# ScalarE's Silu for the shared gate halves, and a fifth C product per slot on GpSimd

## What was changed

The gate of the shared expert was `0.5 x * (1 + tanh(x / 2))`: on ScalarE a tanh, a halved copy and an addition of one per half, and on GpSimd their product. It becomes one Silu per half on ScalarE, both halves behind the decay of n = 7 (they were behind n = 6 and n = 8). GpSimd takes five of a slot's sixteen C products, n = 1, 4, 7, 10 and 13, VectorE eleven; the order in which TensorE sums them follows. The ring of GpSimd's two buffers and VectorE's six is indexed so that five and eleven per slot fit.

```diff
@@ -32,15 +32,15 @@
 RING_H, RING_G, RING_P = 3, 6, 2
 
 
-POOL_N = (1, 5, 9, 13)
+POOL_N = (1, 4, 7, 10, 13)
+PRODUCTS_BEFORE = ((1,), (4, 7), (10,), (13,))
 DVE_N = tuple(n for n in range(NS) if n not in POOL_N)
-ORDER = (0, 2, 3, 1, 4, 6, 7, 5, 8, 10, 11, 9, 12, 14, 15, 13)
+ORDER = (0, 2, 3, 1, 5, 6, 4, 8, 9, 7, 11, 12, 10, 14, 15, 13)
 NV, NP = len(DVE_N), len(POOL_N)
 SKIP_AT, DU_AT = 8, 2
 EXPS_AT, SOFT_AT, LOGS_AT, GAP_AT, CLEAR_AT = (3, 4, 5, 6), 7, 8, (11, 12, 13, 14), 10
 RSTD_AFTER = 1
 BEYOND = 2240
-SWISH_AFTER = 0
 BY_SCALAR = (1, 2)
 
 
...
@@ -50,7 +50,7 @@
 LATE_AT = (0, 0, 0, 1, 1, 2, 2, 3, 3, 5, 5, 6, 6, 6, 6, 6, 6)
 XN_TURN_AT = (12, 9)
 MOMENTS_AT, VARIANCE_AT, OFFSET_AT = (11, 12), (10, 0), (13, 3)
-JOIN_AT, GATE_AT, HT_AT, XN_AT, XNT_AT = 7, (6, 8), 2, (14, 10), (15, 15)
+JOIN_AT, GATE_AT, HT_AT, XN_AT, XNT_AT = 7, 7, 2, (14, 10), (15, 15)
 TAKE_AT, LOGITS_AT, GATED_AT, HIDDEN_AT, STATS_AT, ADD_AT = 2, 5, 4, (9, 13), (8, 1), 15
 
 
...
@@ -651,10 +652,10 @@
                     add_turned(m_du, False, False)
                 if n in POOL_N:
                     pe.wait_ge(gp_ready, i * NP + by_pool(n) + 1)
-                    tile = g_p[:, by_pool(n) % RING_P, :]
+                    tile = g_p[:, (q * NP + by_pool(n)) % RING_P, :]
                 else:
                     pe.wait_ge(g_ready, i * NV + by_vector(n) + 1)
-                    tile = gs[:, (q * NV + by_vector(n)) % RING_G, :]
+                    tile = gs[:, by_vector(n) % RING_G, :]
                 add_turned(tile, m == 0, m == NS - 1).then_inc(ymm_done, 1)
 
             def xn_turn(j, x1_count):
...
@@ -984,10 +985,7 @@
             def gate(fx, c):
                 act.wait_ge(gate_ready, 2 * fx[0] + c + 1)
                 act.wait_ge(h_ready, 1 + 2 * fx[0])
-                f(f_sg[:, c, :], GU[c][:, 0:I], ACT.Tanh, scale=0.5)
-                f(f_g[:, c, :], GU[c][:, 0:I], ACT.Copy, scale=0.5).then_inc(sg_ready, 1)
-                act.wait_ge(sg_ready, 2 * fx[0] + c + 1)
-                f(f_sg[:, c, :], f_sg[:, c, :], ACT.Identity, bias=1.0).then_inc(raised, 1)
+                f(f_sg[:, c, :], GU[c][:, 0:I], ACT.Silu).then_inc(sg_ready, 1)
 
             def hT_copy(fx, c):
                 act.wait_ge(hT_ready, 1 + 2 * fx[0] + c + 1)
...
@@ -1061,12 +1059,9 @@
                     if rows and n == HT_AT:
                         hT_copy(j, 0)
                         hT_copy(j, 1)
-                    if n in GATE_AT:
-                        c = GATE_AT.index(n)
-                        if rows:
-                            gate((j[0] + 1, (q + 1) % TB), c)
-                        elif q == DT - 1:
-                            gate((0, 0), c)
+                    if n == GATE_AT and (rows or q == DT - 1):
+                        for c in range(2):
+                            gate((j[0] + 1, (q + 1) % TB) if rows else (0, 0), c)
                     if rows and n == XN_AT[q > 0]:
                         xn(j, ((b - 1) * 2 + q // 2) * 16)
                     if rows and n == XNT_AT[q > 0]:
...
@@ -1227,15 +1222,14 @@
                         for done, count in (((xin_ready, B * DT),), ((u_ready, B * DT),), ((u_stored, 16 * B), (xd_ready, B)), ((sz_stored, 16 * B),))[gr]:
                             pool.wait_ge(done, count)
                     else:
-                        times_c(*((b, q - 1) if q else (b - 1, DT - 1)), POOL_N[gr])
+                        for n in PRODUCTS_BEFORE[gr]:
+                            times_c(*((b, q - 1) if q else (b - 1, DT - 1)), n)
                     pool.wait_ge(b_loaded[gr], b * 16 + 16)
                     if not (isinstance(b, int) and i == 0):
                         pool.wait_ge(scan_done, (i - 1) * NS + gr * GRP + GRP)
                     part_ = dbu[:, gr * GRP:(gr + 1) * GRP, :]
                     w = m_w[:, 0:1, :].to_broadcast([P, GRP, L])
                     g.tensor_tensor(part_, Bs[:, gr * GRP:(gr + 1) * GRP, :], w, ALU.mult).then_inc(dbu_ready, 1)
-                    if rows and gr == SWISH_AFTER:
-                        swish(((b - 1) * DT + q, q))
                     if rows and q == 1 and gr == RSTD_AFTER:
                         rstd(((b - 1) * DT, 0))
                 if rows and q:
...
@@ -1249,13 +1243,8 @@
                 if not (isinstance(i, int) and i == 0 and at < RING_P):
                     j, m = (i, POOL_N[at - RING_P]) if at >= RING_P else (i - 1, POOL_N[at - RING_P + NP])
                     pool.wait_ge(ymm_done, j * NS + ORDER.index(m) + 1)
-                g.tensor_tensor(g_p[:, at % RING_P, :], h_p[:, at % RING_P, :], Cs[:, n, :], ALU.mult).then_inc(gp_ready, 1)
-
-            def swish(f):
-
-                for c in range(2):
-                    pool.wait_ge(raised, 2 * f[0] + c + 1)
-                    g.tensor_tensor(f_sg[:, c, :], f_sg[:, c, :], f_g[:, c, :], ALU.mult).then_inc(swish_ready, 1)
+                buf = (q * NP + at) % RING_P
+                g.tensor_tensor(g_p[:, buf, :], h_p[:, buf, :], Cs[:, n, :], ALU.mult).then_inc(gp_ready, 1)
 
             def rstd(j):
                 pool.wait_ge(var_ready, j[0] + 1)
...
@@ -1269,15 +1258,10 @@
                     slot(b, q, True)
             first = NT - TB
             for n in POOL_N:
-                if n == POOL_N[SWISH_AFTER + 1]:
-                    swish((first, 0))
                 times_c(B - 1, DT - 1, n)
             for q in range(TB - 1):
                 rstd((first + q, q))
-            swish((first + 1, 1))
             rstd((NT - 1, TB - 1))
-            for f in range(first + 2, NT + 2):
-                swish((f, f % TB))
 
 
             pool.wait_ge(tables_ready, 1)
...
@@ -1426,22 +1410,22 @@
                     i, at = b * DT + q, by_pool(n)
                     if not (isinstance(i, int) and i == 0 and at < RING_P):
                         dve.wait_ge(gp_ready, i * NP + at - RING_P + 1)
-                    to = h_p[:, at % RING_P, :]
+                    to = h_p[:, (q * NP + at) % RING_P, :]
                 v.tensor_tensor_scan(to, h, dbu[:, n, :], 0.0, ALU.mult, ALU.add).then_inc(scan_done, 1)
 
             def times_c(b, q, n):
                 k, i, at = q * NS + n, b * DT + q, by_vector(n)
                 dve.wait_ge(scan_done, b * STEPS + k + 1)
-                if n % GRP == 0:
+                if n == min(m for m in DVE_N if m // GRP == n // GRP):
                     dve.wait_ge(c_loaded[n // GRP], b * 16 + 16)
                 if isinstance(i, int) and i == 0 and at < RING_G:
                     dve.wait_ge(z_turned, TB * (B - 1))
                     dve.wait_ge(dtp_ready, DT * (B if at >= RING_G - 2 else B - 1))
                 else:
 
-                    j, m = (i, DVE_N[at - RING_G]) if at >= RING_G else (i - 1, DVE_N[at - RING_G + NV])
+                    j, m = (i, DVE_N[at - RING_G]) if at >= RING_G else (i - 1, DVE_N[max(a for a in range(NV) if a % RING_G == at)])
                     dve.wait_ge(ymm_done, j * NS + ORDER.index(m) + 1)
-                v.tensor_tensor(gs[:, (q * NV + at) % RING_G, :], HS[k % RING_H][:], Cs[:, n, :], ALU.mult).then_inc(g_ready, 1)
+                v.tensor_tensor(gs[:, at % RING_G, :], HS[k % RING_H][:], Cs[:, n, :], ALU.mult).then_inc(g_ready, 1)
 
             def take_y(b, i, q, copied):
 
...
@@ -1491,7 +1475,7 @@
                 offset(j, f_mv[:, j[1], 0:1], -1.0)
 
             def hidden(f, c):
-                dve.wait_ge(swish_ready, 2 * f[0] + c + 1)
+                dve.wait_ge(sg_ready, 2 * f[0] + c + 1)
                 dve.wait_ge(up_ready, 2 * f[0] + c + 1)
                 dve.wait_ge(hT_ready, 1 + 2 * f[0])
                 v.tensor_tensor(f_h[:, c, :], f_sg[:, c, :], GU[c][:, 0:I], ALU.mult).then_inc(h_ready, 1)
```

More of the change, by code:

```diff
@@ L170, in program @@
         f_sg = sb("f_sg", [P, 2, I])
-        f_g = sb("f_g", [P, 2, I])
+        sb("f_end", [P, 2, I])
         f_h = sb("f_h", [P, 2, I])
@@ L260, in program @@
             xt0_loaded xt1_loaded xt2_loaded xt3_loaded var_ready rstd_ready norm_ready xn_ready xn0_stored xn1_stored xnT_ready xnT_copied lg_ready lg_copied
-            gate_ready up_ready sg_ready raised swish_ready h_ready hT_ready hT_copied down_ready down_added out_stored
+            gate_ready up_ready sg_ready h_ready hT_ready hT_copied down_ready down_added out_stored
             trash_stored rt_max rt_exp rt_mask rt_rank rt_oh rt_table tables_ready
@@ L281, in program @@
          xt0_loaded, xt1_loaded, xt2_loaded, xt3_loaded, var_ready, rstd_ready, norm_ready, xn_ready, xn0_stored, xn1_stored, xnT_ready, xnT_copied, lg_ready,
-         lg_copied, gate_ready, up_ready, sg_ready, raised, swish_ready, h_ready, hT_ready, hT_copied, down_ready, down_added,
+         lg_copied, gate_ready, up_ready, sg_ready, h_ready, hT_ready, hT_copied, down_ready, down_added,
          out_stored, trash_stored, rt_max, rt_exp, rt_mask, rt_rank, rt_oh, rt_table,
-         tables_ready) = [s[n] for n in names[at:at + 44]]
```

(2 more changed lines are left out.)

## The computation

```python
# mixer: hidden_states = ctx, z = layernorm(x)
def step(state, inp):
    d, b, c, u = inp
    dA = jnp.exp(d[..., None] * A)                  # [batch, 512, 16]
    state = state * dA + (d * u)[..., None] * b[:, None, :]
    y = jnp.einsum('bdn,bn->bd', state, c)
    return (state, y)
_, ys = jax.lax.scan(step, state0, (dt_t, B_t, C_t, u_t))
...
y = (y + D * u) * silu(z)
x = x + swapaxes(y, 1, 2)
# feed-forward on x_n = layernorm(x): 16 experts, top 2, and a shared expert of width 704
gu_s = x_n @ shared_gate_up                         # [2048, 1408]
y = experts(x_n) + (silu(gu_s[..., :704]) * gu_s[..., 704:]) @ shared_down
out = x + y
```

## Baseline

| | before |
|---|---|
| time, median of 3 runs | 1036.01 us (1034.84 to 1038.16) |
| span of the profiled execution | 1030.9 us |
| whole span: TensorE, VectorE, GpSimd, ScalarE busy | 87%, 80%, 72%, 51% |
| 350 to 450 us: TensorE, VectorE, GpSimd, ScalarE busy | 94.59, 99.68, 98.85, 64.04 us of 100 |
| 550 to 650 us: the same | 92.24, 58.99, 14.47, 29.20 us of 100 |
| decay, L974 | 256 of 686 ns |
| scan, L1430 | 1215 ns each |
| 300 to 550 us: ScalarE waits with L974 for the C products of L1444 | 82.0 us in 86 waits |

### Its profile

One profiled execution on the slowest core, in us unless ns is written; L12 is line 12 of the kernel. 1 busy time (PEld: TensorE's weight loads), 2 busy tenths in 40 slices (PEclk: granted clock), 3 DMA queues, 4 the chain that ended last, 5 costly groups with the idle time before them and its releaser, 6 DMA issues.

```text
span 1030.9 us, 16676 instructions
## 1 busy us (share of the span) xinstructions
PE 896.9 (87%) x4352; PEld 653.6 (63%) x4353; DVE 823.2 (80%) x1348; ACT 530.8 (51%) x1000; POOL 744.6 (72%) x465
## 2 busy tenths in 40 slices
PE   6787556679999899989999999889999999998993
PEld 2333244556666566656666565659988999897993
DVE  5787899999999899989999616766989979898000
ACT  3767734456665666656665322135544555454551
POOL 1536699889999899989993101148877798787873
PEclk9788666789999999999999989989999999999998
DMA  6467832482228522562210410254767667684433
GB/s 205 152 248 287 341 104 87 158 294 77 70 63 307 181 81 82 208 239 80 82 61 31 155 52 11 91 174 113 225 162 215 179 186 221 156 243 94 79 61 41
DMA packets 70259, 151.94 MB, mean 147 GB/s; under 512 B 7601, under 2 KB 24881, under 8 KB 64578
## 3 DMA queue, kind: packets, MB, share of 16 engines
q1 hardware_dynamic: 59682, 126.78, 35.5%
q0 software_dynamic: 10528, 24.65, 11.9%
HBM read 112.61 MB, written 38.80 MB: 147 GB/s over the span
## 4 chain that ended last, share of the span: by engine, by line
PE 47%; DVE 24%; issue 16%; POOL 5%; DMA 4%; ACT 2%; DVEq 1%; SPq 0%; POOLq 0%; ACTq 0%
PE bank L694 7%; PE bank L798 6%; PE bank L800 6%; PE bank L799 6%; DVE bank L1430 6%; PE bank L713 6%; DVE gs L1444 4%; PE bank L640 4%; PE bank L569 3%; DVE e_gu_lo L1595 2%; DMA m_u<-u_scratch 2%; DVE e_gu_hi L1594 2%; PE bank L787 1%; DVE h_p L1430 1%; PE bank L596 1%
## 5 line engine op out<-in xcount | busy, mean ns | idle before, releaser
L1236 POOL TENSOR_TENSOR dbu<-bcs,m_w 128x2048 f32<-128x2048 f32 x64 | 295.6, 4620 | 20.1 <-DMA u_scratch<-p_u 8.5
L974 ACT ACTIVATE bank<-m_dt,c_a 128x512 f32<-128x512 f32 x256 | 171.7, 686 | 166.4 <-DVE gs L1444 166.2
L1430 DVE TENSOR_TENSOR_SCAN bank<-bank,dbu 128x512 f32<-128x512 f32 x192 | 229.7, 1215 | 11.3 <-issue 6.5
L694 PE MATMUL bank<-ws_gu,f_xnT 128*128 128x352 f32 x576 | 191.3, 473 | 2.0 <-ACT f_hT L996 2.0
L640 PE MATMUL bank<-ident,gs 128*128 128x128 f32 x768 | 132.5, 304 | 52.0 <-DVE gs L1444 44.1
L640 PEld LDWEIGHTS bank<-ident,gs 128*128 128x128 f32 x768 | 96.4, 154 | 105.8 <-DVE gs L1444 82.9
L694 PEld LDWEIGHTS bank<-ws_gu,f_xnT 128*128 128x128 f32 x576 | 106.6, 197 | 49.0 <-issue 5.0
L798 PE MATMUL bank<-e_gu_hi,e_xT_hi 128*128 x376 | 130.0, 346 | 7.1 <-POOL e_xT_lo L1298 5.0
L1444 DVE TENSOR_TENSOR gs<-bank,bcs 128x512 f32<-128x512 f32 x192 | 126.9, 667 | 0.0
L800 PE MATMUL bank<-e_gu_hi,e_xT_lo 128*128 x376 | 121.8, 324 | 0.0
L799 PE MATMUL bank<-e_gu_lo,e_xT_hi 128*128 x376 | 121.8, 324 | 0.0
(11 more groups left out here) (176 smaller groups left out, 1688.2 us busy)
## 6 DMA issues: line engine op xcount, KB each, us to landing
bcs<-bc_scratch SPq DMA_DIRECT2D x32, 1024.0 KB, 9.0
e_gu<-in_wgu SPq DMA_DIRECT2D x16, 1408.0 KB
e_dn<-in_wdn SPq DMA_DIRECT2D x16, 512.0 KB
out_rows<-xt SPq DMA_DIRECT2D x18, 256.0 KB, 2.1
p_x<-in_x SPq DMA_DIRECT2D x4, 1024.0 KB, 6.8
u_scratch<-p_u SPq DMA_DIRECT2D x4, 1024.0 KB, 4.4
silu_z_scratch<-p_sz SPq DMA_DIRECT2D x4, 1024.0 KB, 5.6
dt_scratch<-p_dt SPq DMA_DIRECT2D x4, 1024.0 KB, 4.4
```

The source lines that it names most:

```text
L694: last = mm(dst[:, 0:I], lhs[t], ws_gu[:, t, off:off + I], start=t == 0, stop=t == KH - 1)
L974: f(HS[k % RING_H][:], m_dt[:, q % 2, :], ACT.Exp, scale=c_a[:, q, n:n + 1]).then_inc(exp_done, 1)
L1236: g.tensor_tensor(part_, Bs[:, gr * GRP:(gr + 1) * GRP, :], w, ALU.mult).then_inc(dbu_ready, 1)
L1430: v.tensor_tensor_scan(to, h, dbu[:, n, :], 0.0, ALU.mult, ALU.add).then_inc(scan_done, 1)
```

## A guess before measuring

The prediction took VectorE to bound the scan stage, busy 99.7 of 100 us, with GpSimd close behind. It summed 9.5 - 5 + 3.5 = 8 us less, to 1028 us, with a range of 1021 to 1039 us.

## On the chip

The edit cost 0.74% of the run time.

The kernel got slower: 1045.11 us against 1037.09 us for the kernel before in the same runs, a ratio of 1.0074 with a 95% interval of 1.0042 to 1.0106. The profiled execution spans 1040.3 us against 1030.9 us, 9.4 us more.

A forecast was written before the change was run, and what follows sets the result against it.

The forecast's parts named there:

- saving on VectorE: Scan stage: one C product of 668 ns fewer in each of 16 slots, up to 10.7 us, 9.5 us after overlap.
- stall by table loads: Between exp 7 and exp 8: two 1.28 us loads in each of 13 slots stall some 0.4 us a slot, 5 us.
- 3.5 us won behind the scan: Behind the scan: waits for the first gather and for the experts' first Silu's table load shrink, about 3.5 us.
- the fifth product: GpSimd, per slot: 1.28 us more, two 0.94 us gate products fewer with shared rows; 0.6 us less, just under the slot.
- a way to be slower: Scan slots: loads stall exps 1.3 us in 13 slots, TensorE's late start adds 0.3 us: 21 against 13 us, 1044 us.
- the prediction's own window: From the product freeing exp 6's bank to scan 8: VectorE has 5.6 us of work, ScalarE about 5.5 us, no margin.

The follow-up runs named there:

- the two kernels with the first slot mended: The changed kernel with slot 0's GpSimd products n = 1 and 4 made early: 1033.95 us; the same plus Tanh for the shared expert's Silu: 1028.06 us.
- five kernels of the experiments: Changed kernel with: products early, 1033.95 us; Tanh, 1037.25; both, 1028.06; four GpSimd products and old order, 1066.55; products early plus gate at n = 6, 1044.90.
- the seven kernels: The kernel before (1037.09 us), the changed kernel (1045.11 us) and the five variants of the changed kernel run as experiments (1028.06 to 1066.55 us).
- the two kernels with the shortest slots: The changed kernel with Tanh for the shared expert's Silu: 1037.25 us; the same plus slot 0's two GpSimd products made early: 1028.06 us.
- the one with the longest: The changed kernel with only the gate's half: Silu at n = 7, but four GpSimd products and the order of before: 1066.55 us.

## Looking back

### Why the prediction was wrong

The prediction was 1028 us, with a range to 1039 us and 0.70 for faster; measured were 1045.11 us, 0.74% slower than before. It forecast a saving on VectorE of 9.5 us, a stall by table loads of 5 us, and 3.5 us won behind the scan. What sank it is a wait that was no part of the sum, and the 3.5 us behind the scan didn't come either.

**The main cause, left out: GpSimd's ring of two buffers in the first slot.** The prediction counted the fifth product as 1.28 us of GpSimd's time, which the engine had. It didn't ask what states 4 and 7 in the place of 5 do to the ring. The third scan into the ring moves from n = 9 to n = 7, and in the first slot GpSimd is late, because its groups of `dbu` wait 8.55 us for a store and its first product comes behind them. VectorE stood still for 7.79 us, slot 0 grew from 37.4 to 46.0 us, and nothing behind it took that up, as VectorE has no idle time to give. With the two products of that slot made earlier on GpSimd and nothing else changed, the kernel took 1033.95 us, and 0.9993 of the kernel before (0.9967 to 1.0020). This 8.6 us is the largest term of the change in the profile, and without it there is no loss. The prediction also had a way to be slower, at 1044 us, by a stall of 1.3 us a slot at the table loads. The measured time is near that number by chance: that stall was 0.4 us.

**The saving of VectorE, right.** The forecast was 668 ns a slot, less the overlap, 9.5 us. With the loads away a steady slot is 26.75 us against 27.28 us, 0.53 us a slot; over slots 1 to 15, the loop's starts aside, it is 7.8 us. Slot 0 isn't in that number.

**The stall by the table loads, right in its mechanism, near in its size partly by luck.** The forecast was that Silu and Exp take turns, that the two loads lie between the decays of n = 7 and n = 8, and that VectorE then stands still for some 0.4 us a slot. In a steady slot of the changed kernel the interval from VectorE's product of n = 6 to the scan of n = 8 is 1.03 us instead of 0.59 us:

```profile
410.83 0.67 DVE L1428 TENSOR_TENSOR gs<-bank,bcs 128x512 f32<-128x512 f32 x1
...
415.97 0.67 DVE L1428 TENSOR_TENSOR gs<-bank,bcs 128x512 f32<-128x512 f32 x1
417.00 2.35 DVE L1414 TENSOR_TENSOR_SCAN bank<-bank,dbu 128x512 f32<-128x512 f32 x2 [0.36 <-ACT bank L975]
```

That is 0.44 us, and against the kernel with Tanh in the place of Silu, which needs no loads, 0.05 us more come at the slot's end: 0.50 us together. The 0.4 us did not follow from the prediction's own window, 5.6 us of VectorE against 5.5 us of ScalarE, which leaves no stall. VectorE's instructions overlap by some 0.09 us each, which the prediction counted in the saving but not here: from the end of the product of n = 3 (411.50 us) to the moment at which the scan of n = 8 could have started (416.56 us) are 5.1 us, and ScalarE's decay of n = 8 was there after 5.5 us. With Tanh, slots 3 to 15 were together 6.4 us shorter, the loop's starts aside, against 5 us forecast, and the kernel took 1037.25 us. Between the two kernels with the first slot mended the same difference is 4.4 us. The loads alone thus take most of what the product saves: 27.25 us against 27.28 us in a steady slot.

The Trainium skill ("ScalarE: Activation LUTs", What ACT_TABLE_LOAD costs) puts a switch at 1283 ns of load and some 1380 ns of drain, 2.66 us together. The load's length agrees with the rows here, which have 1.28 us. The drain doesn't show: the pass before ends at 412.83, the load runs from 412.85, and the Silu starts at 414.14, so a switch costs 1.31 us, and the measurement decides. By an estimate from the page's 2.66 us the stall would have been some 2.7 us larger in each slot, which no slot shows. That Exp and Tanh share a set (the Trainium skill, "ScalarE: Activation LUTs", Table sets: the hidden batching unit) agrees with the run with Tanh, which has no load between a decay and the gate.

**The gain behind the scan, wrong.** The prediction took the first gather of the experts' rows and the first table load of the experts to lie on the path, and expected 3.5 us when both waits shrink. In the kernel before, the gather followed GpSimd's last gate product at 668.14 us. It did move, from 6.9 us behind the start of the last copy into the router's tables to 0.5 us behind it, and TensorE no longer waits for it. But behind the turn of the first expert's rows TensorE also waits for the last residual addition of the shared expert (L1486), and VectorE has 11 us of splitting weights ahead of that. TensorE before, and then TensorE and VectorE in the changed kernel:

```profile
672.13 0.66 PE L787 MATMUL bank<-ident,e_x 128*128 128x128 f32 x4 [1.84 <-DMA e_x<-xn_scratch,t_tok]
...
674.46 8.31 PE L713 MATMUL bank<-ws_dn,f_hT 128*128 128x512 f32 x12 [1.01 <-ACT f_hT L996]
684.81 0.63 PE L787 MATMUL bank<-ident,e_x 128*128 128x128 f32 x4 [2.04 <-issue]
...
685.47 0.32 PE L799 MATMUL bank<-e_gu_lo,e_xT_hi 128*128 x1
```

```profile
679.79 5.42 PE L714 MATMUL bank<-ws_dn,f_hT 128*128 128x512 f32 x12 [0.88 <-ACT f_hT L994]
690.98 1.09 PE L788 MATMUL bank<-ident,e_x 128*128 128x128 f32 x4 [5.76 <-issue]
...
692.16 0.49 PE L800 MATMUL bank<-e_gu_lo,e_xT_hi 128*128 x1
```

```profile
688.40 0.51 DVE L1579 TENSOR_TENSOR e_gu_lo<-e_gu,bank 128x352 fp32r<-128x352 f32 x1
689.06 0.69 DVE L1486 TENSOR_TENSOR xt<-xt,bank 128x512 f32<-128x512 f32 x1
```

TensorE was through with its down product at 685.2 us and stood still for 5.76 us, until VectorE had added it. From the first copy into the tables (668.23 us) to TensorE's step at 690.98 us the changed kernel takes 22.75 us, before it took 23.97 us; from the end of the scan it is 2.2 us less. The experts' first table load is gone too (it came before, between the decays and the gates), but it had lain beside TensorE's work: the first Silu started 3.1 us behind that step with the load, and 4.6 us behind it without.

The rest of the kernel behind that step took 3.2 us longer in the profile, in unchanged code, and 2.7 us of this lie in its first 7 us: from this turn of rows to the next one TensorE takes 7.06 us, against 4.33 us before. The rows show a slower TensorE: its matmuls there take 0.49 us each instead of 0.32 us, and the granted clock from 691 to 697 us is 0.50, its level of 1.2 GHz, where before it was 1.00 from 685 to 691 us. The changed kernel had stood still for the 5.76 us ahead of it. In the kernel before, the lower clock came earlier, in the down product behind the wait for the gather: 8.31 us at a mean of 0.65, against 5.42 us at 1.00 in the changed kernel. So the time that TensorE won by the earlier gather it spent on waiting for VectorE and then on a lower clock. All five kernels of the experiments have this idle time, 5.7 to 5.9 us, and then 5.7 to 7.0 us to the next turn. The remaining 0.5 us is in the stage behind, which took from 338 to 344 us in the seven kernels; what moves it stays open. So the end of the scan to the end of the kernel is 1.0 us longer in the profile, where 3.5 us less were forecast.

**A term that was not seen: the starts of the loop.** At both places where VectorE goes back to the start of its loop over the batches, ahead of slots 8 and 12, it waits for nothing that the profile names ("issue"): before 3.37 and 3.13 us, after 4.80 and 4.69 us, 3.0 us more in all. In all fourteen such places of the seven kernels a packet of the instruction queue starts 2.0 to 2.2 us before the scan that ends the wait, and the DMA engines, with a batch's loads of 1024 KB among their work, are 86% busy or more during the wait. That the wait is for these instructions, and that it is longer because of the traffic, fits but is only argued.

Added up for the profiled executions: 8.6 (slot 0) - 7.8 (products, slots 1 to 15) + 6.4 (loads) + 3.0 (loop's starts) + 1.0 (behind the scan) - 1.8 (the scan began 1.8 us earlier in this execution) = 9.4 us, which is the difference of the two spans.

**What the new gate cost depended on the fifth product.** With Silu for both halves but the four products of before, the kernel took 1066.55 us. By the timelines that is so because n = 4 is then VectorE's: its product frees the bank for the decay of n = 7 later, so the loads start 1.12 us later against the scans, and VectorE has one product (n = 5) less to make while they run. It stood still for 2.06 us a slot instead of 0.36 us. With the five products kept and the first slot's two made early (1033.95 us), moving only the gate from behind n = 7 to behind n = 6 made the kernel take 1044.90 us: there VectorE stood still for 1.55 us a slot. Comparing what each engine still has to do between the freeing of a bank and the scan that wants it, as the prediction did for n = 7 with the five products, was the right way to look, and the two halves of the change can't be priced apart.

### What to carry to other kernels

When work moves to an engine with a small ring, find which iteration uses a ring buffer for the second time, and look at it in the first pass of the loop, where the other engine is behind: a steady slot that comes out even says nothing of it. A table load is cheap or dear by where it stands; count what the other engine still has to do between freeing the buffer and needing the next result, and set the load there, where that is longest. And before a wait behind a stage is counted as a gain, look for the second condition of the same step, which may come only a little earlier, and at the clock that the engine has once it goes on.

### What was not expected of the hardware

- A switch between two tables of ScalarE took 1.31 us from the end of the pass before to the start of the next, with no further idle time.
- The wait at the loop's start varied between 2.0 and 5.6 us on VectorE with nearly the same program around it. It was largest, 5.6 and 5.4 us, in the two kernels with the shortest slots (26.75 us), and smallest, 2.4 and 2.0 us, in the one with the longest. So it may take back a part of what is saved in the slots ahead of it; that the shorter slots are the cause isn't shown.
- After TensorE had stood still for 5.76 us, its granted clock was 0.50 for the next 6 us of work, and its matmuls took 0.49 us instead of 0.32 us.
